# Attention loads in two halves, columns outside a band left out, and values and sums in four column tiles

**Trace summary.** How to read it: one execution, slowest core, us unless ns; L and a number is a source line. 1 busy time by engine, 2 the same in 40 slices (tenths; PEclk the granted TensorE clock), 3 DMA queues, 4 the chain that set the end, 5 groups by cost and what they waited for, 6 DMA issues and landing times. The chain is left out here.

```text
span 6747.6 us, 108860 instructions
## 1 busy us (share of the span) xinstructions
PE 5562.6 (82%) x32468; PEld 3883.4 (58%) x32468; DVE 2679.4 (40%) x5645; ACT 1902.4 (28%) x3796; POOL 1548.4 (23%) x2652
## 2 busy tenths in 40 slices
PE   9799565889739999976888799999998778965995
PEld 7566243555337777765556355555555766734774
DVE  1455443555211111124553356666655444721002
ACT  0354242343111011002341144444444222511110
POOL 1443232222230000012341122222222212522001
PEclk9899787888869999998869899999999889977998
DMA  3998364343222122124443455445553423523334
GB/s 104 247 266 217 121 192 116 96 105 95 85 69 95 66 92 88 63 91 126 113 115 115 108 120 121 117 115 118 120 121 93 127 82 91 136 78 114 142 141 144
DMA packets 746292, 804.06 MB, mean 119 GB/s; under 512 B 296220, under 2 KB 560928, under 8 KB 737952
## 3 DMA queue, kind: packets, MB, share of 16 engines
q1 hardware_dynamic: 665552, 608.29, 33.6%
q0 software_dynamic: 68832, 172.85, 8.9%
q10 hardware_dynamic: 11760, 21.11, 0.9%
HBM read 586.88 MB, written 214.91 MB: 119 GB/s over the span
## 5 line engine op out<-in xcount | busy, mean ns | idle before, releaser
L1486 DVE TENSOR_REDUCE rec_nmax<-rec_S 112x1 f32<-112x1024 f32 x512 | 627.1, 1225 | 550.3 <-PE rec_S L1375 550.3
L2407 PE MATMUL exp_ring<-exp_hT,exp_w 128*128 128x280 f32 x3072 | 731.8, 400 | 12.7 <-DVE exp_hT L2468 7.9
L2392 PE MATMUL exp_ring<-exp_xT,exp_w 128*128 128x280 f32 x3072 | 730.1, 400 | 4.5 <-DVE exp_o L2484 3.4
L2407 PEld LDWEIGHTS exp_ring<-exp_hT,exp_w 128*128 128x128 f32 x3072 | 581.2, 190 | 158.2 <-DVE exp_hT L2468 9.9
L2392 PEld LDWEIGHTS exp_ring<-exp_xT,exp_w 128*128 128x128 f32 x3072 | 583.8, 190 | 146.6 <-issue 4.5
L1446 ACT ACTIVATE rec_PT<-rec_ST 128x896 f32<-128x896 f32 x512 | 469.5, 917 | 556.8 <-PE rec_ST L1395 556.8
L1408 PE MATMUL rec_O<-rec_PT,rec_V 128*64 128x224 f32 x4096 | 516.4, 375 | 0.5 <-ACT rec_W L1456 0.5
L1394 PE MATMUL rec_ST<-rec_Q,rec_K 96*128 96x224 bf16 x2048 | 448.8, 265 | 0.0
L1395 PE MATMUL rec_ST<-rec_Q,rec_K 98*128 98x224 bf16 x2048 | 446.9, 264 | 0.0
L1375 PE MATMUL rec_S<-rec_K,rec_Q 96*112 96x512 bf16 x1024 | 341.3, 416 | 116.5 <-DMA rec_K<-scr_pk_h 110.4
L1486 DVE TENSOR_REDUCE xat_nmax<-xat_S 112x1 f32<-112x750 f32 x256 | 238.8, 933 | 301.9 <-PE xat_S L1375 300.6
(11 more groups left out here) (373 smaller groups left out, 9849.0 us busy)
## 6 DMA issues: line engine op xcount, KB each, us to landing
exp_w<-in_w SPq DMA_DIRECT2D x64, 1024.0 KB, 9.0
rec_K<-scr_pk_h SPq DMA_DIRECT2D x192, 256.0 KB, 4.6
exp_w<-in_fc SPq DMA_DIRECT2D x32, 1024.0 KB, 8.8
exp_w<-in_pj SPq DMA_DIRECT2D x32, 1024.0 KB, 13.0
rec_K<-scr_pk_m SPq DMA_DIRECT2D x128, 256.0 KB, 5.0
rec_rows<-scr_pv SPq DMA_DIRECT2D x64, 512.0 KB
xat_K<-scr_ck_h SPq DMA_DIRECT2D x96, 187.5 KB, 4.0
rec_K<-scr_pk_l SPq DMA_DIRECT2D x64, 256.0 KB, 6.0
```

The lines of the kernel that those rows point to most:

```text
L1486: nc.vector.tensor_reduce(nmax[i][:, a:a + 1], S[:, :, 0:ncb], mybir.AxisListType.XY, ALU.max, negate=True).then_inc(max_done.sem, 1)
L2392: ins = nc.tensor.matmul(bank[:, :hc], w1s[:, c, f * 128:(f + 1) * 128], xT[:, c, s * hc:(s + 1) * hc], start=(c == 0), stop=(c == C - 1))
L2407: ins = nc.tensor.matmul(bank[:, :hc], w2s[:, f, c * 128:(c + 1) * 128], hT[:, f, s * hc:(s + 1) * hc], start=(f == 0), stop=(f == FC - 1))
```

**Starting point.**

- time, median of 3 runs: 6769.41 us (6767.95 to 6772.4)
- the profiled execution: 6750.41 us, span 6747.6 us
- TensorE products, busy: 5562.6 us, 82% of the span
- TensorE weight loads, busy: 3883.4 us, 58%
- VectorE, ScalarE, GpSimd, busy: 40%, 28%, 23%
- granted TensorE clock, mean: 0.9
- rec1, window 3805 to 5225 us: TensorE busy 1290.91 of 1420 us, clock 0.96, DMA share 0.49
- xat0, window 1040 to 1745 us: TensorE busy 581.72 of 705 us, clock 0.84, DMA share 0.41

**Computes.**

```python
s = q[b, h] @ k[b, h].T              # 224 x 750, 224 x 1024 or 224 x 224, scaled
s = where(masked, -inf, s)           # win1 only: keys i-64 .. i
e = exp(s - max(s, axis=-1))
ctx = (e @ v[b, h]) / sum(e, axis=-1)
x_next = layernorm(x + ctx_of_all_heads @ w_o + b_o)   # after several of them
```

**Change tried.** Four parts. In `token_stage` GpSimd adds the bias for step s+2, not s+1, at the start of its step s. In `long_attention` the loads come in two sets of six, each with an event of its own: the scores wait for the first set, the transposed scores for the second. The product of `PT` with a 64-column `V` becomes two products, with 32 columns of values and with 32 columns of ones, into four blocks of 32 rows of `O`; GpSimd then sorts a pair with two copies of 64 rows in place of four of 32. In `short_attention` queries, keys and values of a whole batch element (four groups) are loaded at once, in two sets of six, and two batch elements make one step of the loop; with the mask, the columns that it rules out wholly are left out of scores, transposed scores, exponentials and value products.

```diff
+            if res is not None:
+                add_bias(0, 0)
+
             def step(it, s, front, back):
-                if front and res is not None:
-                    add_bias(it, s + 1)
+                if front and res is not None and not (isinstance(it, int) and 2 * it + s + 2 >= steps):
+                    add_bias(it, s + 2)
...
-        V = [r.sb(f"V{u}", [kt, nt, 4, 64]) for u in range(GB)]
+        V = [r.sb(f"V{u}", [kt, nt, 4, HD]) for u in range(GB)]
+        ones = r.sb("ones", [kt, HD])
...
-        qk_loaded = [r.event(f"qk_loaded{u}", 16 * 12) for u in range(GB)]
+        qk_loaded = [[r.event(f"qk_loaded{u}{s}", 16 * 6) for s in range(2)] for u in range(GB)]
...
-                    for which, (src, dst, row) in enumerate(((q, Q[u], g), (k, K[u], gk))):
-                        order = ((0, 0, 1), (1, 0, 2)) if which == 0 else ((0, 1, 0), (1, 2, 0))
-                        for s in range(2):
+                    for s in range(2):
+                        for src, dst, row, order in ((k, K[u], gk, ((0, 1, 0), (1, 2, 0))), (q, Q[u], g, ((0, 0, 1), (1, 0, 2)))):
                             for j in range(3):
                                 part = src[order[s][j]]
                                 sp.dma_start(dst[s][32 * j:32 * j + 32, :, :],
                                              part[bass.ds(row * 128, 128), :].rearrange("(h p) t -> p h t", p=32)
-                                             ).then_inc(qk_loaded[u].sem, 16)
+                                             ).then_inc(qk_loaded[u][s].sem, 16)
...
-                for i in range(2):
-                    h = 2 * (n % 2) + i
-                    pool.wait_ge(sorted_out.sem, sorted_out.at(it, n, 2 * i))
-                    pool.nop(nofuse=True)
-                    nc.gpsimd.tensor_copy(val[w][32 * h:32 * h + 32, :], W[n % 2][64 * i:64 * i + 32, :]).then_inc(sorted_out.sem, 1)
-                    pool.wait_ge(sorted_out.sem, sorted_out.at(it, n, 2 * i + 1))
-                    pool.nop(nofuse=True)
-                    nc.gpsimd.tensor_copy(tot[w][32 * h:32 * h + 32, :], W[n % 2][64 * i + 32:64 * i + 64, :]).then_inc(sorted_out.sem, 1)
+                rows_of_pair = slice(64 * (n % 2), 64 * (n % 2) + 64)
+                pool.wait_ge(sorted_out.sem, sorted_out.at(it, n, 0))
+                pool.nop(nofuse=True)
+                nc.gpsimd.tensor_copy(val[w][rows_of_pair, :], W[n % 2][0:64, :]).then_inc(sorted_out.sem, 1)
+                pool.wait_ge(sorted_out.sem, sorted_out.at(it, n, 1))
+                pool.nop(nofuse=True)
+                nc.gpsimd.tensor_copy(tot[w][rows_of_pair, :], W[n % 2][64:128, :]).then_inc(sorted_out.sem, 1)
...
-                    e = qk_loaded[u]
+                    e = qk_loaded[u][0]
...
+                if n % 2 == 0 and j == 0:
+                    e = qk_loaded[u][1]
+                    pe.wait_ge(e.sem, e.now(it, e.per))
...
                 for t in quarter[j]:
                     for i in range(2):
-                        ins = nc.tensor.matmul(O[64 * i:64 * i + 64, 0:T], V[u][:, t, 2 * (n % 2) + i, :], PT[n % 2][i][:, t, :],
+                        nc.tensor.matmul(O[32 * i:32 * i + 32, 0:T], V[u][:, t, 2 * (n % 2) + i, :], PT[n % 2][i][:, t, :],
+                                         start=(t == 0), stop=(t == nt - 1), skip_group_check=True)
+                    for i in range(2):
+                        ins = nc.tensor.matmul(O[64 + 32 * i:96 + 32 * i, 0:T], ones[:, :], PT[n % 2][i][:, t, :],
...
-    GB = HG
+    kw, qw = ((0, T), (0, T)), ((0, T), (0, T))
+    if mask is not None:
+        kw, qw = ((0, TP + 64), (TP - 64, TP + 64)), ((0, TP + 64), (TP, TP))
+    KW, at = kw[0][1], (0, qw[0][1])
+    QW = at[1] + qw[1][1]
+    vw = ((0, 0, T, True), (1, 0, T, False)) if mask is None else ((1, TP, T, True), (0, TP, TP + 64, False), (0, 0, TP, True))
+    GB = 2 * HG
     NP = 2 * GB
-    steps = B
+    steps = B // 2
...
-        Q = [[r.sb(f"Q{u}{s}", [128, 4, T], BF16) for s in range(2)] for u in range(GB)]
-        K = [[r.sb(f"K{u}{s}", [128, 4, nk], BF16) for s in range(2)] for u in range(GB)]
-        rows = [r.sb(f"rows{u}", [kt, nt, 128]) for u in range(GB)]
+        Q = [[r.sb(f"Q{b}{s}", [128, H, T], BF16) for s in range(2)] for b in range(2)]
+        K = [[r.sb(f"K{b}{s}", [128, H, nk], BF16) for s in range(2)] for b in range(2)]
+        rows = [r.sb(f"rows{b}", [kt, HG * nt, 128]) for b in range(2)]
         V = [r.sb(f"V{u}", [kt, nt, 4, 64]) for u in range(GB)]
-        PT = [r.sb(f"PT{w}", [kt, 2, nt, T]) for w in range(2)]
+        PT = [r.sb(f"PT{w}", [kt, 2, QW]) for w in range(2)]
...
-            with sp.Fori(0, B) as it:
-                for u in range(GB):
-                    g = it * HG + u
-                    sp.wait_ge(st_done.sem, st_done.at(it, 2 * u + 1 - NP))
+            with sp.Fori(0, steps) as it:
+                for b in range(2):
+                    sp.wait_ge(st_done.sem, st_done.at(it, 2 * HG * b + 2 * HG - 1 - NP))
                     sp.nop(nofuse=True)
-                    for which, (src, dst) in enumerate(((q, Q[u]), (k, K[u]))):
-                        order = ((0, 0, 1), (1, 0, 2)) if which == 0 else ((0, 1, 0), (1, 2, 0))
-                        for s in range(2):
+                    for s in range(2):
+                        for src, dst, order in ((k, K[b], ((0, 1, 0), (1, 2, 0))), (q, Q[b], ((0, 0, 1), (1, 0, 2)))):
                             for j in range(3):
                                 part = src[order[s][j]]
                                 sp.dma_start(dst[s][32 * j:32 * j + 32, :, :],
-                                             part[bass.ds(g * 128, 128), :].rearrange("(h p) t -> p h t", p=32)
-                                             ).then_inc(qk_loaded[u].sem, 16)
-                    sp.wait_ge(v_made.sem, v_made.at(it, u - GB))
+                                             part[bass.ds((it * 2 + b) * D, D), :].rearrange("(h p) t -> p h t", p=32)
+                                             ).then_inc(qk_loaded[b][s].sem, 16)
+                    sp.wait_ge(v_made.sem, v_made.at(it, HG * b + HG - 1 - GB))
                     sp.nop(nofuse=True)
-                    sp.dma_start(rows[u][:, :, :], v[bass.ds(g, 1), :, :].rearrange("o (t p) d -> p (o t) d", p=kt)
-                                 ).then_inc(v_loaded[u].sem, 16)
+                    sp.dma_start(rows[b][:, :, :], v[bass.ds((it * 2 + b) * HG, HG), :, :].rearrange("g (t p) d -> p (g t) d", p=kt)
+                                 ).then_inc(v_loaded[b].sem, 16)
...
-                        dst = S[:, i, a * T:(a + 1) * T]
-                        ins = nc.tensor.matmul(dst, Q[u][0][0:96, h, a * TP:(a + 1) * TP], K[u][0][0:96, h, :], start=True, stop=mask is None)
+                        dst, keys = S[:, i, a * KW:(a + 1) * KW], slice(kw[a][0], kw[a][0] + KW)
+                        ins = nc.tensor.matmul(dst, Q[b][0][0:96, h, a * TP:(a + 1) * TP], K[b][0][0:96, h, keys], start=True, stop=mask is None)
                         if mask is not None:
-                            ins = nc.tensor.matmul(dst, identb[:TP, :TP], mask_q[:, a, :], start=False, stop=True)
+                            ins = nc.tensor.matmul(dst, identb[:TP, :TP], mask_q[:, a, keys], start=False, stop=True)
...
-                        dst = ST[n % 2][:, i, t * T:(t + 1) * T]
-                        nc.tensor.matmul(dst, K[u][0][0:96, h, t * kt:(t + 1) * kt], Q[u][0][0:96, h, :], start=True, stop=False)
+                        dst, cols = ST[n % 2][:, i, at[t]:at[t] + qw[t][1]], slice(qw[t][0], qw[t][0] + qw[t][1])
+                        nc.tensor.matmul(dst, K[b][0][0:96, h, t * kt:(t + 1) * kt], Q[b][0][0:96, h, cols], start=True, stop=False)
                         if mask is not None:
-                            nc.tensor.matmul(dst, identb[:kt, :kt], mask_k[:, t, :], start=False, stop=False)
-                        ins = nc.tensor.matmul(dst, K[u][1][0:98, h, t * kt:(t + 1) * kt], Q[u][1][0:98, h, :], start=False, stop=True)
+                            nc.tensor.matmul(dst, identb[:kt, :kt], mask_k[:, t, cols], start=False, stop=False)
+                        ins = nc.tensor.matmul(dst, K[b][1][0:98, h, t * kt:(t + 1) * kt], Q[b][1][0:98, h, cols], start=False, stop=True)
...
-                for t in range(nt):
+                for x, (t, lo, hi, begin) in enumerate(vw):
                     for i in range(2):
-                        ins = nc.tensor.matmul(O[64 * i:64 * i + 64, 0:T], V[u][:, t, 2 * (n % 2) + i, :], PT[n % 2][:, i, t, :],
-                                               start=(t == 0), stop=(t == nt - 1), skip_group_check=True)
+                        off = at[t] - qw[t][0]
+                        ins = nc.tensor.matmul(O[64 * i:64 * i + 64, lo:hi], V[u][:, t, 2 * (n % 2) + i, :], PT[n % 2][:, i, off + lo:off + hi],
+                                               start=begin, stop=(x == len(vw) - 1), skip_group_check=True)
...
```

(74 more changed lines are left out.)

**Estimate beforehand.** It took TensorE to set the pace in the two long attentions, and summed 6769 - 160 - 50 - 35 + 15 + 20 = 6559, say 6555 us. Predicted range 6480 to 6670 us.

**Outcome.** The kernel now needs 7.3% less time.

The changed kernel takes 6273.99 us (6261.4 to 6310.5, 4 runs) against 6770.9 us of the kernel before (6767.95 to 6774.32): a ratio of 0.9275, 95% interval 0.9234 to 0.9315. The two profiled executions lie only 440 us apart: 6750.41 us before, and after it the slowest of the four, 6310.5 us, at a mean granted clock of 0.917 where the other three had 0.923 to 0.926.

A forecast was written before the change was run, and what follows sets the result against it.

The forecast's parts named there:

- the price of a wait: In rec1 and xat0, nearly all of TensorE's waits for keys, 110.4 and 68.0 us, should go: about 160 us.
- The out stages: TensorE waits 62.0 us for a bank VectorE has not read; adding the bias a step earlier saves about 50 us.
- Four column tiles: Long attentions' value products: four column tiles assumed to overlap as two do, so sixteen take about as long as eight.
- charged 20 us: Long attentions: cost added for issuing the doubled number of value products, 20 us.
- The feared 634 us: Long attentions, strongest way to slower: only two products overlap, 0.90 us more 704 times, kernel about 7190 us; slower 0.19.
- The left-out columns: In win1, TensorE streams some 30% less per pair; 35 us off the 211 us of its 64 pairs.
- Whole-batch loads: Both short attentions start later, 15 us charged, about cancelling waits of 18.9 and 7.3 us before scores that may go.

**Why the prediction was wrong in size.**

**The main cause.** Early loads keep TensorE busy at full clock through both long attentions. With nothing else changed than two sets of six loads, those for the scores first, in the place of one set of twelve, the kernel took 6453.88 us against 6767.04, 313 us less, and the two long attentions, xat0 and rec1, went from 628 and 1376 us to 488 and 1224.

**The step that failed: the price of a wait.** The forecast took TensorE's waits for the loads, 110.4 us in rec1 and 68.0 us in xat0, and put the gain at about 160 us. The mechanism was right, the waits are gone. The term was too small: the two stages got 301 us shorter. It held nothing for the clock. TensorE had run at a mean clock of 0.87 in xat0 and 0.97 in rec1, and in xat0, after a wait of 2.51 us, at 0.50 for about 9 us. That part stands in no list of waits, since TensorE counts as busy in it. The sum fits: xat0 lost 142 us, 68 of waits and 74 of slow work; 74 us lost at half speed are 148 of 630 us spent there, which makes a mean clock of 1 - 0.5 x 148 / 630 = 0.88, and 0.87 was read. In rec1 159 = 110 + 49 us, or 0.96 in the same way, and 0.97 was read. The profile before had both clocks (0.84 and 0.96 in its somewhat wider windows), and the forecast did not use them.

**That it is the clock was shown apart from the loads.** With useless products in the place of the wait, the loads kept their place in the program, and useful work stood back 92 us in xat0 where it had waited 68; the stage still got 50 us shorter, at a clock of 1.00. Without the 92 us it is 486 us, as in the changed kernel.

The Trainium skill, in "TensorE: Matmul & The Clock Gate", section "What's actually happening", says that the throttled clock is the default and that activity releases it, with 1.2 and 2.4 GHz as the two levels. The trace agrees: 0.50 after the idle 2.51 us, 1.00 after some 9 us of work.

**The out stages, by the same step.** In the out stages VectorE adds the biased residual to the output projection, and the forecast took 50 us off TensorE's wait of 62.0 us for that. The bias a step earlier, alone, gave 99 us (6667.66 us against 6767.04). In the second out stage half of the gain was idle time and half was busy time, at a clock of 0.89 where it had been 0.80; the clock's share was not taken apart by a run.

**Four column tiles: right that they are free.** The forecast assumed that four 32-column products overlap as two of 64 columns had, and charged 20 us for issuing them. (What it counts as products are the trace's records, two to a product; its ratios hold all the same.) Four records start within about 0.02 us, a quarter of sixteen lasts 0.89 us where eight took 0.90 us, and the tiles alone gave 6775.74 us against 6767.04, a ratio of 1.001 (0.9989 to 1.0032). The feared 634 us, if only two overlapped, did not come. The 20 us are neither shown nor excluded by that run, whose interval goes from 7 us less to 22 us more; in the changed kernel, where the loads are split too, the attentions took 10 us less than with the loads split alone.

The Trainium skill, in "TensorEngine Tiling (Array Packing)", section "Tiling Modes", lists four 32-column tiles at 128 rows and says that tiles work independently. The trace agrees: records of four tiles start within about 0.02 us.

**The left-out columns: right.** The windowed attention, win1, got 40 us shorter (211.3 to 171.4 us); 35 were forecast. Whole-batch loads were to cost 15 us at the starts of the two short attentions; the traces show 3.6 and 2.9 us. The waits for loads there, 15.5 and 4.8 us, are gone, as the forecast thought possible, but waits for VectorE's maxima grew from 3.4 to 8.6 us in att1 and from 2.3 to 14.8 us in win1. The short attention's change alone gave 61 us by the medians.

**What to carry to other kernels.**

Where TensorE sets the pace, price a repeated wait by the wait and by the clock behind it: read the granted clock of the stage, and count the busy time that full clock would save as well. In xat0 that second part (74 us) was larger than the first (68 us). When the waits go away in a stage whose clock reads 0.87, expect the stage to fall to its work at full clock, as xat0 did from 628 to 486 us, not just by the waits; and a halved set of loads ahead of the first use did it here without moving a byte less.

**What was not expected of the hardware.**

A pause of 2.51 us, in a group of some 20 us, was followed by some 9 us at a clock of 0.50. Another of 2.68 us in the same stage, from 1211.3 us, was followed first by full clock and then by a much shorter slow stretch, as these windows of the kernel before show:

```profile
1212.00:1214.00 2.00, 0.00 (x1) 1.00 0.49 114
1214.00:1216.00 2.00, 2.00 (x16) 0.85 0.36 109
1216.00:1218.00 2.00, 2.00 (x11) 0.50 0.04 12
1218.00:1220.00 2.00, 2.00 (x14) 0.80 0.00 0
1220.00:1222.00 2.00, 2.00 (x17) 1.00 0.00 0
```

So a wait of about the same length costs differently from group to group. And useless work paid: 92 us of products that nobody reads made xat0 50 us shorter.
